# Tap weights turned by TensorE instead of recomputed, and turned windows of x read from DRAM

## The chip, the cores and the metric

The kernel runs on one core of one Trainium2 chip. The metric is the device time of one execution in microseconds (us), and the median of several executions is compared. TensorE is called PE, VectorE DVE, ScalarE ACT, GpSimd POOL, and SP is the engine whose queue starts most transfers.

## The reference

A layer of sampled attention on an image of 16 by 16 pixels, 2 images, 64 channels, 4 heads, and behind it an ordinary attention and a gated feed-forward layer over the 256 pixels as tokens. In the first layer each head has 4 directions of 8 steps, so 32 sampling points per pixel, at offsets that are the same for every pixel:

```
avg  = x.mean(axis=(2, 3));  dirs = (avg @ dir_W.T + dir_b), each scaled to unit length
off  = dirs * linspace(-0.5, 0.5, 8)                      # 4 heads x 32 points
sK, sV = bilinear(K at base + off), bilinear(V at base + off), clipped at the border
attn = softmax(q . sK * SCALE);  o = sum(attn * sV)
gn   = group norm of o over each head;  x = Wo @ (gn * gn_w + gn_b) + bo + x
# then: t = t + attention(ln(t));   t = t + gated feed-forward(ln(t)) for the 127 best tokens of an image
```

## The kernel before, in words

All points of a pixel lie within 4 pixels of it. The image is cut into 32 blocks of 2 by 4 pixels; a block and its surroundings make a window of 10 by 12 = 120 cells, cut out of a padded x (`xp`) into `xw` by eight copies (units of four windows) that DVE, ACT and POOL share. A block has 8 places (pixels), and for each place the bilinear weight of a cell is hat_x times hat_y of its distance to the sampling point: `taps[cell, place, point]`, 120 by 8 by 256 (2 images x 4 heads x 32 points). The weights of a place are those of place 0 shifted by a fixed number of cells, `SHIFT`.

The stages, in order: (1) `wqk`, the product of Wq and Wk by head, times x gives `qk`, copied by DVE (image 0) and ACT (image 1); beside it the directions: a sum over x, a product, then on DVE `dirs`, `dirs2`, `norm` (two steps), on ACT `lnorm` and `rnorm`, on DVE `unit` and `offs`. (2) `g`, the products of the windows with `qk`, eight units of 8 products each (L426), copied out in turn by DVE and ACT. (3) `taps`: ACT makes dist_x and hat_x for four columns (L726, L729), DVE away_y, dist_y, nhat_y for two rows and then eight products (L909). (4) sampled scores (L439) in two halves of four places, softmax on DVE and ACT, `pr`; PE turns `pr` (L459), and DVE and ACT copy it into `prblk` (L950, L743), two heads each. (5) window weights `wf` (L473) for eight places from `prblk` and `taps_t`, the turned taps of place 0 padded on both sides; copied out in turn by ACT and DVE. (6) averages (L508) of the turned windows `xwt` with `wf`, four units; `ox` copies; outputs (L520) by `wv_heads`. (7) group norm: statistics, a product with `head_mean` (L541), `oc`, `wo_s`, then the centre product (L546). (8) the attention over tokens and the feed-forward layer, which the change leaves as they are.

`xwt` is made by PE: 32 transposes of windows (L408), spread over the program in eight groups, each copied out of PSUM by ACT (L708).

A product of f32 words stands in the trace as two records, a transpose as one. The order on each engine is written out by hand, and semaphores join the engines. SP starts four loads and the two stores, ACT three loads. Where PE would be idle, it runs products of 512 columns on a zero tile (`keep_busy`, L377). The places named `xw_copy`, `qk_copy`, `g_copy`, `shifted_copy`, `w_copy` and `patches` below are helpers for one unit of the stage.

Of the kernel before, what the change touches and what calls it, by code (L numbers as in the profile page):

```python
# [32 lines left out]
ALU = mybir.AluOpType  # L33
# [7 lines left out]
P = H * W  # L41
BH = B * HEADS
KEYS = STRIPS * STEPS
REACH = 4
# [41 lines left out]
def program(nc, x_d, xp_d, qk_d, mid_d, l0_d, l1_d, ffn_d, out_d):  # L86
    ctx = ExitStack()
    with ctx:
# [37 lines left out]
        dist_x = sb("dist_x", [128, BJ, BH * KEYS])  # L126
        away_y = sb("away_y", [128, BI, BH * KEYS])
        dist_y = sb("dist_y", [128, BI, BH * KEYS])
        hat_x = sb("hat_x", [128, BJ, BH * KEYS])
        nhat_y = sb("nhat_y", [128, BI, BH * KEYS])  # L130
# [9 lines left out]
        prblk = sb("prblk", [128, B, PLACES, BLOCKS, HEADS])  # L140
# [57 lines left out]
        away_ready, disty_ready, haty_ready, taps_ready = sem("away_ready"), sem("disty_ready"), sem("haty_ready"), sem("taps_ready")  # L198
# [6 lines left out]
        xwt_done, xwt_ready, wv_zeroed, wv_ready = sem("xwt_done"), sem("xwt_ready"), sem("wv_zeroed"), sem("wv_ready")  # L205
# [24 lines left out]
        s_ps, prt_ps, tapst_ps = (bank[1], bank[2]), (bank[1], bank[2]), bank[3]  # L230
        W_BANK = (0, 6, 7, 1, 0, 6, 7, 1)
        XWT_BANK = (7, 0, 4, 5, 4, 7, 3, 5)
        OX_BANK, o_ps = (1, 2, 4, 3), (bank[5], bank[6])
        cwo_ps = bank[3]
# [11 lines left out]
        XW_ON_POOL, XW_ON_ACT, XW_ON_DVE = (5, 6, 7), (1, 3), (0, 2, 4)  # L246
# [49 lines left out]
        def w_copy_aps(s):  # L296
            return (wf[:, :, s, :].rearrange("p k (b h) -> p b k h", b=B),
                    bank[W_BANK[s]][0:WIN, 0:P].rearrange("p (b k h) -> p b k h", b=B, h=HEADS))

# [27 lines left out]
        def _(pool):  # L327
# [10 lines left out]
            pool.wait_ge(xp_loaded, 16)  # L338
            for bi in XW_ON_POOL:
                pool.tensor_copy(*xw_copy_aps(bi)).then_inc(xw_pool, 1)  # L340

            pool.memset(prblk[:, :, :, :, :], 0.0).then_inc(pr_zeroed, 1)

# [6 lines left out]

            pool.wait_ge(l0_loaded, 16)
            pool.tensor_scalar(wo_gn[:, 1, :], field("l0", "wo"), field("l0", "gn_w"), None, ALU.mult).then_inc(wo_gn_ready, 1)
            pool.wait_ge(x_loaded, 16)
            pool.wait_ge(wo_bias_ready, 1)
            pool.tensor_scalar(xb[:, :], x[:, :], wo_bias[:, :], None, ALU.add).then_inc(xb_ready, 1)  # L355
# [15 lines left out]
        def _(pe):  # L371
# [20 lines left out]
            for h in range(HEADS):  # L392
                mm(bank[QK_BANK[h]][:, 0:P], wqk[:, h, :], x[:, :], start=True, stop=True).then_inc(qk_done, 1)
                if h == 1:
# [9 lines left out]
            def turned_windows(n):  # L404

                wait_windows(pe, n)
                for m in range(NJ):
                    last = pe.transpose(bank[XWT_BANK[n]][0:WIN, 128 * m:128 * m + 128], window(NJ * n + m), eye[:, :])  # L408
                last.then_inc(xwt_done, 1)

            pe.wait_ge(eye_ready, 1)
            turned_windows(0)
            turned_windows(1)


            pe.wait_ge(qk_act, HEADS)
            pe.wait_ge(qk_dve, HEADS)
            pe.wait_ge(dirs_ready, 1)
            for u in range(BLOCKS // GB):
# [9 lines left out]
            wait_units(pe, 5, G_ON_ACT, 8, g_act, g_dve)  # L429
            turned_windows(2)  # L430
            keep_busy(2, bank[1])
# [765 lines left out]
```

## Time and profile before

| | |
|---|---|
| median of 3 runs | 66.01 us (65.71 to 66.42) |
| the profiled execution | 66.15 us, of which 64.4 us are its span |
| PE busy | 52.8 us, 82% |
| DVE busy | 39.6 us, 62% |
| ACT busy | 32.4 us, 50% |
| POOL busy | 10.5 us, 16% |
| read from HBM | 1.75 MB |

The span runs from the first to the last instruction; the other 1.75 us lie around it. A busy PE includes the products on the zero tile. Starts are us from the span's start.

### The profile page before, as it was taken

What the parts mean: (1) busy time and instruction counts of PE and PEld (TensorE: products, weight loads), DVE (VectorE), ACT (ScalarE), POOL (GpSimd) and SP (SyncE); (2) the same over time, 40 slices, a digit from 0 to 9 for tenths busy, and PEclk for the clock granted to TensorE, in tenths of its full rate; (3) what the DMA queues carried; (4) which work ended last, traced back from release to release, by engine and by line L of the source; (5) the groups of instructions that cost most, each with busy time, mean ns of one, the idle gap of its engine ahead of it and who ended that gap; (6) DMA issues with size and microseconds to landing.
All of it is one profiled execution on the core that took longest, in us unless ns stands there. A gap on an engine that the chain in (4) does not pass through costs nothing.

```text
span 64.4 us, 1982 instructions
## 1 busy us (share of the span) xinstructions
PE 52.8 (82%) x829; PEld 38.6 (60%) x829; DVE 39.6 (62%) x113; ACT 32.4 (50%) x73; POOL 10.5 (16%) x27
## 2 busy tenths in 40 slices
PE   4999938792869858999996958799989999769940
PEld 1336827591569656869974725365547979336730
DVE  2804998999999968452131640553996307699870
ACT  2402963799953999960202053342022948359800
POOL 5700999400000320000000000000000000453000
DMA  0989400000000000000000000000000000000002
GB/s 0 253 278 360 189 7 0 0 10 0 0 10 0 0 5 0 0 10 0 0 10 0 0 0 0 0 0 5 10 0 0 0 0 10 0 0 0 0 0 82
DMA packets 1240, 2.00 MB, mean 31 GB/s; under 512 B 144, under 2 KB 720, under 8 KB 1232
## 3 DMA queue, kind: packets, MB, share of 16 engines
q1 hardware_dynamic: 800, 1.35, 6.0%
q10 hardware_dynamic: 432, 0.53, 2.7%
q8 instruction: 6, 0.10, 0.6%
q14 instruction: 2, 0.02, 0.1%
HBM read 1.75 MB, written 0.13 MB: 29 GB/s over the span
## 4 chain that ended last, share of the span: by engine, by line
PE 44%; ACT 19%; DVE 17%; DMA 8%; issue 5%; POOL 2%; SPq 1%; DVEq 0%; ACTq 0%; POOLq 0%
DMA xp<-x_padded 8%; PE psum L508 6%; PE psum L473 5%; PE psum L377 4%; PE psum L596 3%; PE psum L573 3%; PE psum L607 3%; ACT hat_x L729 3%; DVE taps L909 3%; ACT dist_x L726 3%; DVE qk L854 3%; ACT xwt L708 2%; PE psum L631 2%; ACT prblk L743 2%; PE psum L520 2%
## 5 line engine op out<-in xcount | busy, mean ns | idle before, releaser
L377 PE MATMUL psum<-idle_bf 128*128 128x512 bf16 (+1 forms) x33 | 10.7, 431 | 0.9 <-POOL idle_bf L328 0.9
L360 POOL TENSOR_SCALAR xn2t<-t,tmv,trstd 128x64 f32<-128x64 f32 x2 | 1.1, 577 | 32.7 <-ACT trstd L812 32.7
L377 PEld LDWEIGHTS psum<-idle_bf 128*128 128x128 bf16 x33 | 3.2, 111 | 5.2 <-issue 2.8
L426 PE MATMUL psum<-qk,xw 128*64 128x64 f32 (+1 forms) x128 | 4.5, 223 | 1.8 <-ACT qk L704 1.0
L1011 DVE TENSOR_REDUCE spread<-psum 128x2 f32<-128x512 f32 x8 | 4.9, 685 | 1.4 <-PE psum L573 1.4
L408 PE MATMUL psum<-eye,xw 128*120 128x128 f32 x32 | 4.3, 273 | 1.4 <-ACT g L721 1.4
L426 PEld LDWEIGHTS psum<-qk,xw 128*56 128x56 f32 (+1 forms) x128 | 4.0, 134 | 2.3 <-ACT qk L704 1.2
L805 ACT ACTIVATE pe<-psum 128x512 f32<-128x512 f32 x8 | 4.1, 603 | 2.0 <-PE psum L596 2.0
L473 PE MATMUL psum<-prblk,taps_t 128*120 128x128 f32 x32 | 4.2, 279 | 0.9 <-ACT prblk L743 0.6
L473 PEld LDWEIGHTS psum<-prblk,taps_t 128*120 128x120 f32 x32 | 3.7, 183 | 1.5 <-DVE prblk L950 0.9
L408 PEld LDWEIGHTS psum<-eye,xw 128*120 128x120 f32 x32 | 3.6, 137 | 1.6 <-ACT g L721 1.5
L708 ACT ACTIVATE xwt<-psum 120x512 f32<-120x512 f32 x8 | 4.3, 596 | 0.0
L508 PEld LDWEIGHTS psum<-wf,xwt 120*64 120x64 f32 x128 | 3.9, 138 | 0.7 <-issue 0.7
L607 PEld LDWEIGHTS psum<-v,pe 128*64 128x64 f32 x128 | 3.9, 138 | 0.5 <-issue 0.3
L508 PE MATMUL psum<-wf,xwt 120*64 120x32 f32 x128 | 4.1, 223 | 0.0
L607 PE MATMUL psum<-v,pe 128*64 128x17 f32 x128 | 4.1, 211 | 0.0
L773 ACT ACTIVATE ox<-psum 128x256 f32<-128x256 f32 x2 | 0.8, 383 | 5.2 <-PE psum L508 5.2
L954 DVE COPY wf<-psum 120x256 f32<-120x256 f32 x4 | 1.7, 425 | 2.4 <-PE psum L473 2.4
L909 DVE SCALAR_TENSOR_TENSOR taps<-nhat_y,hat_x 128x256 f32<-128x256 f32 x8 | 2.9, 419 | 0.1
L743 ACT ACTIVATE prblk<-psum 32x256 f32<-32x256 f32 x4 | 2.5, 627 | 0.1
L355 POOL TENSOR_SCALAR xb<-x,wo_bias 128x256 f32<-128x256 f32 x1 | 0.9, 924 | 10.0 <-ACT wo_bias L758 10.0
L975 DVE COPY ox<-psum 128x256 f32<-128x256 f32 x2 | 0.8, 425 | 2.8 <-PE psum L508 2.8
(148 smaller groups left out, 107.7 us busy)
## 6 DMA issues: line engine op xcount, KB each, us to landing
pack_ffn<-pack_ffn_dram SPq DMA_DIRECT2D x1, 481.5 KB, 6.5
pack_l<-pack_l_dram SPq DMA_DIRECT2D x1, 322.0 KB, 5.7
xp<-x_padded SPq DMA_DIRECT2D x1, 288.0 KB, 5.1
pack_l<-pack_l_dram ACTq DMA_DIRECT2D x1, 257.0 KB, 5.4
pack_mid<-pack_mid_dram ACTq DMA_DIRECT2D x1, 135.5 KB, 2.6
x<-x_dram ACTq DMA_DIRECT2D x1, 128.0 KB, 2.5
out_dram<-fin SPq DMA_DIRECT2D x2, 64.0 KB, 1.6
pack_qk<-pack_qk_dram SPq DMA_DIRECT2D x1, 96.0 KB, 2.7
```

Of the source, the lines that this page charges most:

```text
L377: mm(free[:, 0:width], idle_bf[:, :].to_broadcast([128, 128]), idle_bf[:, :].to_broadcast([128, width]), start=True, stop=True)
L408: last = pe.transpose(bank[XWT_BANK[n]][0:WIN, 128 * m:128 * m + 128], window(NJ * n + m), eye[:, :])
L426: last = mm(bank[G_BANK[u]][part, PLACES * BH * m:PLACES * BH * (m + 1)], window(n)[:, part], qk[:, PLACES * n:PLACES * n + PLACES, :, :], ...
L473: last = mm(bank[W_BANK[s]][0:WIN, 128 * b:128 * b + 128], taps_t[:, b, PAD - SHIFT[s]:PAD - SHIFT[s] + WIN], prblk[:, b, s, :, :], start= ...
L508: last = mm(bank[OX_BANK[u]][part, PLACES * HEADS * m:PLACES * HEADS * (m + 1)], xwt[:, n, part], wf[:, n, :, own], start=True, stop=True)
L573: last = mm(bank[S1_BANK[b][h]][:, P * s:P * s + P], qx[lane, b, 128 * s:128 * s + 128], kx[lane, b, :], start=True, stop=True)
L607: last = mm(o1_ps[b][part, at:at + HD + 1], pe1[:, HEADS * b + h, tc, 128 * s + 64 * j:128 * s + 64 * j + 64], v1[:, tc, HEADS * b + h, :] ...
L708: act.activation(xwt[:, NJ * n:NJ * n + NJ, :].rearrange("p m c -> p (m c)"), bank[XWT_BANK[n]][0:WIN, :], ACT.Copy).then_inc(xwt_ready, 1)
L743: act.activation(*prblk_aps(half, h), ACT.Copy).then_inc(prblk_act, 1)
L805: act.activation(pe1[:, HEADS * b + h, :, :].rearrange("p c t -> p (c t)"), bank[ST_BANK[b][h]][:, :], ACT.Exp, scale=SCALE).then_inc(pe1_ ...
L909: dve.scalar_tensor_tensor(out=taps[:, di, dj, :], in0=nhat_y[:, di, :], scalar=-1.0, in1=hat_x[:, dj, :], op0=ALU.mult, op1=ALU.mult).the ...
L1011: dve.tensor_reduce(spread[:, b, :, h, HD], bank[S1_BANK[b][h]][:, :].rearrange("p (s t) -> p s t", s=2), AX.X, ALU.max).then_inc(max_read ...
```

## The change

Four things change together.

- Taps: only place 0 is computed (one dist_x, dist_y, hat_x on ACT, one nhat_y and one product on DVE). PE turns it (`turned_taps`), ACT copies it into the padded `taps_t`, and PE turns seven shifted views of `taps_t` back (`shifted_taps`) into the taps of places 1 to 7, copied out by DVE and ACT in four pieces (`shifted_copy`). These stand between the units of `g`.
- Turned windows: the host lays `x_turned` out in DRAM, and SP loads `xwt` in eight transfers of 120 x 512 words, each behind a wait on a step of PE. The transposes L408 and the copies L708 go. The loads of the packs l1 and ffn move behind them on SP.
- Layout of `prblk`: heads before blocks, so that its copies write 32 words in a row instead of single words 16 bytes apart; the `wf` copies now read PSUM with a step of 32 words.
- Order: POOL does its memsets and the `wv_heads` copies before its window copies, which are four now; `qk` copies and the steps of the directions change places on DVE and ACT; the bias products (`cwo`) move from the scores to just before the averages; averages 3 comes before outputs 0; the product with `head_mean` comes before the transposes of `xb`; `wo_gn` and `xb` move from POOL to ACT, and one `wo_s` from ACT to DVE.

```diff
-        XW_ON_POOL, XW_ON_ACT, XW_ON_DVE = (5, 6, 7), (1, 3), (0, 2, 4)
+        XW_ON_POOL, XW_ON_ACT, XW_ON_DVE = (1, 5, 6, 7), (3,), (0, 2, 4)
...
-            return (prblk[rows, :, places, :, h].rearrange("p b s k -> p b (s k)"),
-                    prt_ps[half][rows, 0:P].rearrange("p (b m) -> p b m", b=B))
+            return (prblk[rows, :, places, h, :],
+                    prt_ps[half][rows, 0:P].rearrange("p (b s k) -> p b s k", b=B, k=BLOCKS))
...
+            def load_turned(n):
+                sync.dma_start(xwt[:, NJ * n:NJ * n + NJ, :].rearrange("p n c -> p (n c)"),
+                               turned_d[:, NJ * 128 * n:NJ * 128 * (n + 1)]).then_inc(turned_loaded[n], 16)
+
+            for n in range(4):
+                sync.wait_ge(g_done, 2 * n + 1)
+                load_turned(n)
+            for half in range(2):
+                sync.wait_ge(s_done, half + 1)
+                load_turned(4 + half)
+            sync.wait_ge(prt_done, 1)
+            load_turned(6)
+            sync.wait_ge(w_done, 1)
+            load_turned(7)
+            sync.wait_ge(w_done, 3)
+            sync.dma_start(packs["l1"][:, :], l1_d).then_inc(l1_loaded, 16)
+            sync.wait_ge(ox_done, 1)
             sync.dma_start(packs["ffn"][:, :], ffn_d).then_inc(ffn_loaded, 16)
...
+            def shifted_taps(i):
+
+                places, ps = SHIFTED[i]
+                for n, s in enumerate(places):
+                    for b in range(B):
+                        last = pe.transpose(ps[0:WIN, P * n + 128 * b:P * n + 128 * b + 128],
+                                            taps_t[:, b, PAD - SHIFT[s]:PAD - SHIFT[s] + WIN], eye[:, :])
+                last.then_inc(shifted_done, 1)
+
+            pe.wait_ge(qk_act, HEADS)
+            pe.wait_ge(qk_dve, HEADS)
+            pe.wait_ge(dirs_ready, 1)
+            patches(0)
+            patches(1)
+            patches(2)
+            patches(3)
+            turned_taps()
+            patches(4)
+            pe.wait_ge(tapst_ready, 1)
+            shifted_taps(0)
+            patches(5)
+            shifted_taps(1)
+            patches(6)
+            pe.wait_ge(shifted_dve, 1)
+            shifted_taps(2)
+            patches(7)
+            pe.wait_ge(shifted_act, 1)
+            shifted_taps(3)
...
+            averages(3)
             pe.wait_ge(wv_ready, 1)
             outputs(0)
-            keep_busy(1, bank[0])
-            averages(3)
             outputs(1)
```

On DVE, from the sum over x to the offsets. Before (`norm` is the squared length, whose second step is TENSOR_SCALAR):

```order
L848 TENSOR_REDUCE xsum<-x 128x1
L850 COPY xw<-xp 128x480
L854 COPY qk<-psum 64x256 x2
L861 SCALAR_TENSOR_TENSOR dirs<-psum,pack_mid 128x64
L864 TENSOR_TENSOR dirs<-dirs 128x64
L854 COPY qk<-psum 64x256
L867 TENSOR_TENSOR norm<-dirs 128x32
L854 COPY qk<-psum 64x256
L871 TENSOR_SCALAR norm<-norm 128x32
L874 COPY xw<-xp 128x480
L883 TENSOR_TENSOR unit<-dirs,rnorm 128x64
L887 TENSOR_TENSOR offs<-unit,pack_mid 128x256 x2
```

And with the change:

```order
L865 TENSOR_REDUCE xsum<-x 128x1
L867 COPY xw<-xp 128x480
L885 SCALAR_TENSOR_TENSOR dirs<-psum,pack_mid 128x64
L888 TENSOR_TENSOR dirs<-dirs 128x64
L890 TENSOR_TENSOR norm<-dirs 128x32
L892 TENSOR_SCALAR norm<-norm 128x32
L871 COPY qk<-psum 64x256 x2
L898 TENSOR_TENSOR unit<-dirs,rnorm 128x64
L901 TENSOR_TENSOR offs<-unit,pack_mid 128x256
L871 COPY qk<-psum 64x256 x2
L901 TENSOR_TENSOR offs<-unit,pack_mid 128x256
L867 COPY xw<-xp 128x480
```

All four `qk` copies moved behind the steps of the directions, two of them between the two offsets.

On PE, from the scores to the averages, after the change (L499 are window weights, L518 and L519 the bias products, L530 the averages, L542 the outputs):

```order
L475 MATMUL psum<-taps,g 32x32 x64
L392 MATMUL psum<-idle_bf 128x512 x6
L487 MATMUL psum<-eye,pr 128x128 x2
L392 MATMUL psum<-idle_bf 128x512 x3
L499 MATMUL psum<-prblk,taps_t 120x128 x4
L487 MATMUL psum<-eye,pr 128x128 x2
L499 MATMUL psum<-prblk,taps_t 120x128 x12
L518 MATMUL psum<-pack_l 128x128
L519 MATMUL psum<-pack_l 128x1
L530 MATMUL psum<-wf,xwt 64x32 x64
L542 MATMUL psum<-ox,wv_heads 32x128 x16
```

Before, the same stretch also held the 20 window transposes L408 of groups 3 to 7, and the averages were cut by outputs 0 and one product on the zero tile.

On POOL, the copies ahead of the last norm, after the change (`spread` is the last tile that stands before them in both):

```order
L360 MEMSET spread 128x512
L361 MEMSET prblk 128x2048
L362 MEMSET wv_heads 128x512
L366 COPY wv_heads<-pack_mid 128x2x16 x4
L370 COPY xw<-xp 128x480 x4
L375 TENSOR_SCALAR xn2t<-t,tmv,trstd 128x64 x2
```

Before, the window copies (three) came directly behind `spread`, and `wo_gn` and `xb` behind the `wv_heads` copies.

## Rows read from the trace of the kernel before

**Rows 1.** The chain that ended last, in order of time: start us, us, what.

```profile
1.33 5.13 DMA xp<-x_padded
...
16.89 1.78 DVE taps L909 x5
```

**Rows 2.** Timeline of DVE: start, us, engine, line, operation, tiles, shapes, count.

```profile
5.28 0.40 DVE L848 TENSOR_REDUCE xsum<-x 128x1 f32<-128x256 f32 x1
6.81 1.09 DVE L854 COPY qk<-psum 64x256 f32<-64x256 f32 x2
7.98 0.48 DVE L864 TENSOR_TENSOR dirs<-dirs 128x64 f32<-128x64 f32 x1
8.84 0.18 DVE L867 TENSOR_TENSOR norm<-dirs 128x32 f32<-128x32 f32 x1
9.37 1.26 DVE L871 TENSOR_SCALAR norm<-norm 128x32 f32<-128x32 f32 x1
11.19 0.28 DVE L883 TENSOR_TENSOR unit<-dirs,rnorm 128x64 f32<-128x64 f32 x1 [0.31 <-ACT rnorm L715]
11.51 0.84 DVE L887 TENSOR_TENSOR offs<-unit,pack_mid 128x256 f32<-128x256 f32 x2
```

**Rows 3.** Timeline of POOL, 6 to 11.5.

```profile
6.51 1.88 POOL L340 COPY xw<-xp 128x480 f32<-128x480 f32 x3 [3.71 <-DMA xp<-x_padded]
8.34 1.80 POOL L342 MEMSET prblk<- 128x2048 f32 x1
10.08 0.52 POOL L344 MEMSET wv_heads<- 128x512 f32 x1
10.66 0.73 POOL L348 COPY wv_heads<-pack_mid 128x32 f32<-128x32 f32 x4
```

**Rows 4.** Timeline of all engines, 9.4 to 19, cut to the weights, patches and scores.

```profile
11.06 0.59 ACT L717 ACTIVATE xw<-xp 128x480 f32<-128x480 f32 x1
12.05 0.51 ACT L726 ACTIVATE dist_x<-offs,pack_mid 128x256 f32<-128x256 f32 x1 [0.40 <-DVE offs L887]
12.82 2.05 PE L426 MATMUL psum<-qk,xw 128*64 128x64 f32 x64 [0.43 <-DVE xw L874]
18.57 0.42 DVE L927 TENSOR_REDUCE smax<-psum 128x8 f32<-128x256 f32 x1
18.71 0.76 PE L439 MATMUL psum<-taps,g 120*32 120x32 f32 x64 [0.50 <-DVE taps L909]
```

**Rows 5.** Timeline of ACT, 20.5 to 28.5: copies around the window weights.

```profile
21.84 1.28 ACT L743 ACTIVATE prblk<-psum 32x256 f32<-32x256 f32 x2
23.14 1.58 ACT L708 ACTIVATE xwt<-psum 120x512 f32<-120x512 f32 x3
25.02 1.28 ACT L743 ACTIVATE prblk<-psum 32x256 f32<-32x256 f32 x2
```

**Rows 6.** Groups by form: DVE's copies of `g`: count, busy us, mean ns, idle before.

```profile
L878 DVE COPY g<-psum 120x256 f32<-120x256 f32 x4 | 1.7, 418 | 0.0
```

**Rows 7.** Timeline of PE and ACT from 18 on, cut to the sum's terms.

```profile
19.40 0.49 PE L448 MATMUL psum<-pack_l 128*128 128x128 f32 x2
23.27 1.10 PE L473 MATMUL psum<-prblk,taps_t 128*120 128x128 f32 x8 [0.65 <-ACT prblk L743]
26.40 1.98 PE L473 MATMUL psum<-prblk,taps_t 128*120 128x128 f32 x16
28.99 2.99 PE L508 MATMUL psum<-wf,xwt 120*64 120x32 f32 x96
33.98 0.38 ACT L773 ACTIVATE ox<-psum 128x256 f32<-128x256 f32 x1 [2.51 <-PE psum L508]
34.51 0.64 PE L520 MATMUL psum<-ox,wv_heads 128*32 128x128 f32 x16 [0.57 <-ACT ox L773]
```

**Rows 8.** Stretches: bounds, length, PE, PEld, DVE, ACT, POOL busy, granted clock, DMA.

```profile
14.90:16.30 1.40, 0.02 (x1) 0.06 (x2) 1.40 (x5) 1.37 (x4) 0.00 (x0) 1.00 0.00 0
```

**Rows 9.** The page's DMA issues: KB each, median us to landing.

```profile
pack_ffn<-pack_ffn_dram SPq DMA_DIRECT2D x1, 481.5 KB, 6.5
```

More of the change, by code:

```diff
@@ L125, in program @@
         offs = sb("offs", [128, 2, BH * STRIPS, STEPS])
[L126 to L130, printed above, removed]
+        dist_x = sb("dist_x", [128, BH * KEYS])
+        dist_y = sb("dist_y", [128, BH * KEYS])
+        hat_x = sb("hat_x", [128, BH * KEYS])
+        nhat_y = sb("nhat_y", [128, BH * KEYS])
         taps = sb("taps", [128, BI, BJ, BH * KEYS])
@@ L349, in _ @@
             last.then_inc(wv_ready, 1)
[L351 to L355, printed above, removed]
+            pool.wait_ge(xp_loaded, 16)
+            for bi in XW_ON_POOL:
+                pool.tensor_copy(*xw_copy_aps(bi)).then_inc(xw_pool, 1)
             pool.wait_ge(t2_ready, 1)
@@ L402, in window, with patches @@
                 return xw[:, n, :, :].rearrange("p r w -> p (r w)")
[L404 to L419, printed above, removed]
+            keep_busy(5, bank[0])
+            def patches(u):
                 wait_windows(pe, u)
@@ L428, in _, with turned_taps @@
                 last.then_inc(g_done, 1)
[L429 to L431 removed]
+            def turned_taps():
+                pe.wait_ge(eye_ready, 1)
+                pe.wait_ge(tap_ready, 1)
+                for b in range(B):
+                    last = pe.transpose(tapst_ps[:, 128 * b:128 * b + NT], taps[0:NT, 0, 0, 128 * b:128 * b + 128], eye[0:NT, 0:NT])
+                last.then_inc(tapst_done, 1)
+            def shifted_taps(i):
+                places, ps = SHIFTED[i]
+                for n, s in enumerate(places):
+                    for b in range(B):
+                        last = pe.transpose(ps[0:WIN, P * n + 128 * b:P * n + 128 * b + 128],
[20 more added lines that the diff above has]
+            shifted_taps(3)
             def sampled_scores(half):
[L435 removed]
+                pe.wait_ge(shifted_dve, half + 1)
+                pe.wait_ge(shifted_act, half + 1)
                 for n in range(BH):
@@ L445, in _ @@
             sampled_scores(1)
-            pe.wait_ge(l0_loaded, 16)
-            mm(cwo_ps[:, 256:384], field("l0", "wo_out"), field("l0", "center"), start=True, stop=True)
-            mm(cwo_ps[:, 384:385], field("l0", "wo"), field("l0", "gn_b"), start=True, stop=True).then_inc(cwo_done, 1)
-            for b in range(B):
-                last = pe.transpose(tapst_ps[:, 128 * b:128 * b + NT], taps[0:NT, 0, 0, 128 * b:128 * b + 128], eye[0:NT, 0:NT])
-            last.then_inc(tapst_done, 1)
             def turned_probabilities(half):
@@ L778, in _ @@
             act.activation(grstd[:, :], glnv[:, :], ACT.Exp, scale=-0.5).then_inc(grstd_ready, 1)
-            act.wait_ge(cwo_ready, 1)
-            act.wait_ge(grstd_ready, 1)
-            act.activation(wo_s[:, 0, :], wo_gn[:, 0, :], ACT.Copy, scale=grstd[:, :]).then_inc(cwo_s_ready, 1)
             act.wait_ge(center_done, 1)
@@ L1168 @@
         wk_heads[HD * h:HD * (h + 1), h] = l0["Wk"][HD * h:HD * (h + 1)]
+    padded = np.pad(a["x"], ((0, 0), (0, 0), (REACH, REACH), (REACH, REACH)), mode="edge").reshape(128, HP, WP)
+    windows = np.stack([padded[:, BI * i:BI * i + WI, BJ * j:BJ * j + WJ].reshape(128, WIN) for i in range(NI) for j in range(NJ)], axis=1)
     arrays = {
```

213 lines of the change are left out of this document (102 added, 111 removed).

## The prediction

> **What bounds the kernel now.** I read the chain of waits first, in order of time. It begins with the load of the padded x, issued at 1.33 and waited for 5.13 us, and in the front it changes engine every half microsecond: DVE, ACT, PE. Its longest run on one engine there is five tap products, 1.78 us [rows 1]. So up to the scores the bound is the number of small steps on DVE and ACT, not PE. Then I read DVE's and POOL's timelines against each other [rows 2, 3]: the reader is to see one step that is far too long. The second norm step works on 32 words and takes 1.26 us, where the step before it, also on 32 words, took 0.18. It begins at 9.37 and ends at 10.63, just as POOL's second memset ends (10.08 + 0.52 = 10.60). Third, the timelines of ACT and PE around the window weights [rows 5, 7]: three copies of turned windows (1.58 us) stand between ACT's two pairs of prblk copies. Last, the tail of the averages [rows 7]: the last ox copy at 33.98 delays the outputs at 34.51, with PE doing nothing useful meanwhile.
>
> **The front, up to the scores.** Gone are, on ACT, three dist_x and three hat_x, about 0.5 each [rows 4]; on DVE, seven of the eight tap products (the last five 1.78 [rows 1]) and the two-row steps; on PE, 12 window transposes ahead of the scores. What takes their place is a chain that starts at the norm, and I follow it.
>
> The norm: before, it is ready at 10.63. In the new order the two qk copies ahead of dirs2 are gone, so dirs2 can begin at 7.98 - 1.09 = 6.9 [rows 2], and the load of xp should be in before that, as fewer bytes are asked for at once (an estimate: between 4.8 and 6.46, and only a later one would matter). With nothing in the way the norm would be ready at 6.9 + 0.6 = 7.5 (three steps of about 0.2 [rows 2]). But POOL is in the way. It was idle from 2.80 (6.51 - 3.71 [rows 3]); now it runs prblk's memset, 1.80, wv_heads', 0.52, its four copies, 0.73, and then four window copies at 1.88 / 3 = 0.63 each, without a pause: until 2.80 + 1.80 + 0.52 + 0.73 + 2.51 = 8.35. By the norm step of rows 2, which sat through two POOL memsets, the new one sits until 8.35 too and is ready at about 8.6. I take 8.6; the ends are 7.5 and, should the first window copy on DVE itself be held until 8.35 and everything follow it (0.25 for the rest of the copy, then four steps of about 0.2), 9.4.
>
> The Trainium skill (SBUF — State Buffer, Who interferes with whom) says that a VectorE copy or tensor-scalar step between SBUF tiles, or a step with two SBUF inputs, and a GpSimd instruction take one port pair as an exclusive lock, and the second to come waits until the first is finished. Here that speaks against the change, for it puts four POOL copies beside the norm's steps. The trace agrees that there is a wait, but the norm step in it sat through two instructions (9.37 to 10.63) and not to the end of the first at 10.14. By the rule each of the three steps would wait for at most one copy, and the norm would be ready at 6.9 + 3 x 0.63 + 0.2, no later than 9.0 and more likely 8.4: 0.2 less in the sum than I take.
>
> From the norm: two qk copies 1.09, unit 0.28, an offset 0.42, two qk copies 1.09, the other offset 0.42 [rows 2]: 3.3, so 11.9. Then ACT: dist_y 0.51, hat_x 0.51, its window copy 0.59 [rows 4]: 13.4, overlaps taken off against handovers. That copy is what the fourth unit of patches waits for; the first three, 0.51 each (2.05 for four [rows 4]), have room from 11.5, when all qk copies are out. The tap product and two g copies on DVE lie beside this. From 13.4 PE has five units, 2.56, and two plus 14 transposes at 0.124 (1.98 for 16 records of that shape [rows 7]), 1.98: 17.95. The copies of the shifted taps lie beside PE, one unit later, except the last pair on ACT, g 0.4 and shifted taps about 0.53 (1.58 / 3 [rows 5]). The first scores then run from about 18.05 to 18.85 and the maximum starts at 18.87, before at 18.57 [rows 4]: **+0.3**. So the front gives nothing; what it saves in tap steps, it spends on the qk copies that now stand on the chain and on PE's transposes.
>
> **The softmax to the averages.** From the maximum to the first prblk copies nothing changes: 21.84 - 18.57 = 3.27. A prblk copy of 256 words takes 0.64 (1.28 for two [rows 5]), a copy of as many words with runs of four words 0.42 [rows 6]. The new layout writes runs of 32, so I take 0.42; at worst 0.64 stays. Two at a time, twice: 2 x -0.44. The first pair makes the first window weights start at 23.27 + 0.3 - 0.44 = 23.13. From there to the fifth weights took 26.40 - 23.27 = 3.13 [rows 7]: two weights, the turn, ACT's last window copy, which let its second prblk pair start only at 25.02 [rows 5], and transposes behind weights 3. Now two weights 1.0, the turn 0.4, the pair 0.84 and handovers 0.1: 2.35, so 25.48. That is **-0.9** against 26.40, the +0.3 included. The wf copies read PSUM with a step of 128 bytes; the g copies read with a step of 256 and cost 0.42 [rows 6], so nothing is added. From the fifth weights to the averages 2.59 passed (1.98 of weights, zero products behind it); now the bias products stand there, two records of 0.49 and two small ones [rows 7], about 0.6: also 2.58, no change. The bias products are no longer hidden behind the softmax; what hid there before is exposed now where zero products stood.
>
> **Averages and outputs.** Before: 28.99 to 34.51 + 0.64 = 35.15, so 6.16. After: four units of 2.99 / 3, 3.99, the last ox copy 0.38, handovers 0.19, outputs 0.64 [rows 7]; outputs 0 hide the copy. 5.2: **-0.95**. ACT's wo_gn, two more steps and xb, some 1.5 us, come after the wf copies and are cover for averages 0 and 1: without that cover the first ACT ox copy would be late. Four transpose records of xb, about 0.5, leave the place ahead of the head_mean product, and a wo_s step leaves ACT: between 0 and -0.5, **-0.2** taken, as that product also waits for DVE's statistics.
>
> **The transfers.** Eight of 245 KB, the last issued after the first weights (23.6). Even the slowest row, 481 KB in 6.5 us with all else in flight [rows 9], would bring it by 30.1, and it is asked for at 28.1 + 3.5 = 31.6. The packs l1 and ffn are issued near 25 and 29 and asked for beyond 40. They cost nothing, nor do their issues: SP has no other work, and what is queued behind a wait on SP is the next load alone.
>
> Sum: -0.9 - 0.95 - 0.2 = -2.05 against the profiled run's 66.15 (span 64.4), so 64.1; the median lies 0.14 under that run: **64.0**.
>
> **Rivals.**
> 1. POOL holds DVE harder: the first window copy on DVE waits for POOL's whole chain. For it: the norm step in rows 2. Against it: the load may come while POOL is still in its short wv copies. Norm at 9.4: +0.85, 64.9.
> 2. POOL does not hold DVE: copies may leave gaps where memsets did not. Norm at 7.5: -1.1, 62.9.
> 3. The prblk copies stay at 0.64, as they cover 32 partitions and not 120: +0.88, 64.9.
> 4. The alternation of PE and copies from 13.4 on misses its cover: three handovers (turned taps, shifted pieces 0 and 1), each 0.3 late: +0.9, 64.9.
> 5. Slower: PE's clock. After qk and five zero products PE has nothing from about 8.9 to 11.5, 2.6 us. The longest such pause before is in the stretch 14.90 to 16.30, PE busy 0.02 of 1.40, granted clock 1.00, the upper level, 2.4 GHz [rows 8]. If the clock drops to 1.2 GHz in the longer pause and stays there, the 4.5 us of patches and transposes take up to 9: +4.5, 68.5. It makes the kernel slower once more than 2.0 of those 4.5 are lost. No row shows such a drop.
> 6. The transfers land too late, all eight behind each other from 12 on: only if one took more than 8 us. 67 or so.
>
> **How the numbers follow.** Forecast 0.45, rivals in order 0.15, 0.10, 0.08, 0.12, 0.08, 0.02. The forecast's own range is 63.4 to 64.6. The range for 8 in 10 takes in rivals 1 to 4 and the smaller terms' ends, 62.6 to 65.6; left out are 5, 6 and three of rivals 1, 3, 4 at once. One per cent, 0.66 us, is about what a measurement here tells from no change. Faster by that, under 65.35: 0.45 + 0.10 and nearly all of 1, 3, 4, which together can reach it: 0.84. Within it 0.07, slower 0.09.
>
> **What would show it.** In the profile after: the second norm step ending at about 8.6 with POOL's fourth window copy just done; the fourth unit of patches starting at 13.4 behind ACT's copy; the maximum at 18.9; prblk copies of 0.42; the fifth weights at 25.5; averages and outputs in 5.2; no wait for a turned load; granted clock 1.00 throughout. It is wrong if the front ends later than 19.7, or if the averages wait for a load.

## The result, and the profile after

The changed kernel took **63.65 us** (median of 4 executions, 63.44 to 64.91) beside 66.22 for the kernel before on the same chip (65.71 to 66.71): ratio 0.964, 95% interval 0.956 to 0.972. Medians here are over all executions of a kernel; ratios leave out those more than 1.5% above its fastest, so the two need not move alike.

The profiled execution took 64.91 (span 63.1). Of its page, the busy times and the loads:

```profile
PE 55.6 (88%) x818; PEld 38.8 (61%) x818; DVE 35.5 (56%) x106; ACT 27.0 (43%) x62; POOL 9.5 (15%) x26
...
xwt<-x_turned SPq DMA_DIRECT2D x8, 240.0 KB, 2.9
```

TensorE was busy 82% before, now 88%. The group of the products of x with `wqk` (count, busy us, mean ns), here and in a second profile of the changed kernel (`again`):

```profile
L408 PE MATMUL psum<-x,wqk 128*128 128x256 f32 x8 | 3.9, 648 | 0.0
...
L408 PE MATMUL psum<-x,wqk 128*128 128x256 f32 x8 | 2.1, 386 | 0.0
```

Those eight products took 648 ns each here, 386 in the kernel before and 386 in `again`, where TensorE was busy 85%. So the longer time does not come with the change each time, and `again` is the trace to hold against the one before. DVE's timeline in it, and POOL's:

```profile
7.01 0.23 DVE L888 TENSOR_TENSOR dirs<-dirs 128x64 f32<-128x64 f32 x1
7.27 0.45 DVE L890 TENSOR_TENSOR norm<-dirs 128x32 f32<-128x32 f32 x1
7.75 0.49 DVE L892 TENSOR_SCALAR norm<-norm 128x32 f32<-128x32 f32 x1
8.16 1.06 DVE L871 COPY qk<-psum 64x256 f32<-64x256 f32 x2
9.07 0.20 DVE L898 TENSOR_TENSOR unit<-dirs,rnorm 128x64 f32<-128x64 f32 x1
...
6.49 1.19 POOL L370 COPY xw<-xp 128x480 f32<-128x480 f32 x2
5.72 2.49 POOL L370 COPY xw<-xp 128x480 f32<-128x480 f32 x4
```

Each of POOL's two last lines is a group; the first covers the second and third of the four copies and ends with the third at 7.68 (6.49 + 1.19), the second covers all four and ends at 8.21. The two norm steps end at 7.72 and 8.24. So DVE waited for the copy in progress, twice, and no longer: the norm is ready at 8.24, before at 10.63 [rows 2]. The chain of waits of the same execution (start, us, what), where the fourth unit begins:

```profile
10.81 1.58 PE psum L428 x47
12.39 0.10 issue
12.50 0.66 PE psum L428 x16
```

TensorE's timeline from the turned taps to the scores:

```profile
13.09 0.40 PE L436 MATMUL psum<-eye,taps 108*128 108x108 f32 x2
13.42 0.68 PE L428 MATMUL psum<-qk,xw 128*64 128x64 f32 x16
14.03 0.44 PE L444 MATMUL psum<-eye,taps_t 128*120 128x128 f32 x2
14.40 0.68 PE L428 MATMUL psum<-qk,xw 128*64 128x64 f32 x16
15.01 0.65 PE L444 MATMUL psum<-eye,taps_t 128*120 128x128 f32 x4
15.59 0.68 PE L428 MATMUL psum<-qk,xw 128*64 128x64 f32 x16
...
18.01 1.56 PE L475 MATMUL psum<-taps,g 120*32 120x32 f32 x128
```

The first three units fill TensorE from 10.81 to 12.39, so the fourth, which starts at 12.50, is held by no more than 0.10 behind them; the scores come 5.51 us after it. From start to start a single unit lies 0.61 before what follows (13.42 to 14.03), two transposes 0.37 (14.03 to 14.40), four 0.58 (15.01 to 15.59). Further on, the answers to [rows 4, 5, 7]:

```profile
18.80 0.42 DVE L931 TENSOR_REDUCE smax<-psum 128x8 f32<-128x256 f32 x1 [0.89 <-PE psum L475]
...
22.08 0.78 ACT L769 ACTIVATE prblk<-psum 32x256 f32<-32x256 f32 x2 [0.71 <-PE psum L487]
...
23.01 1.14 PE L499 MATMUL psum<-prblk,taps_t 128*120 128x128 f32 x8 [0.37 <-DVE prblk L954]
...
25.43 2.01 PE L499 MATMUL psum<-prblk,taps_t 128*120 128x128 f32 x16 [0.19 <-DVE prblk L954]
...
28.00 3.92 PE L530 MATMUL psum<-wf,xwt 120*64 120x32 f32 x128 [0.22 <-issue]
31.86 1.28 PE L542 MATMUL psum<-ox,wv_heads 128*32 128x128 f32 x32
...
34.04 0.38 PE L558 MATMUL psum<-gmv,pack_l 128*128 128x2 f32 x2 [0.28 <-DVE gmv L987]
```

| us from the start | before | predicted | `again` |
|---|---|---|---|
| norm ready | 10.63 | 8.6 | 8.24 |
| fourth unit of patches | | 13.4 | 12.50 |
| from there to the scores | | 4.65 | 5.51 |
| maximum starts | 18.57 | 18.87 | 18.80 |
| first, fifth window weights | 23.27, 26.40 | 23.13, 25.48 | 23.01, 25.43 |
| averages start | 28.99 | 28.06 | 28.00 |
| averages and outputs | 6.16 | 5.2 | 5.14 |
| span | 64.4 | 62.35 | 62.3 |

The gain, as this pair shows it: nothing up to the maximum (+0.23), 1.2 between it and the fifth weights, none to the averages (2.57 after the fifth weights, 2.59 before), 1.0 in averages and outputs, 0.1 behind them. The sum comes out where the prediction put it; inside the front two errors cancel.

### The profile page after: what moved, and what is told of

Same layout as the page of the kernel before. It is cut to its first block, busy times and chain, and to the rows that moved or that the text cites. A ratio compares the mean times of both kernels' runs of the same rounds, so it can differ in the third digit from the quotient of the medians.

```text
span 63.1 us, 1939 instructions
## 1 busy us (share of the span) xinstructions
PE 55.6 (88%) x818; PEld 38.8 (61%) x818; DVE 35.5 (56%) x106; ACT 27.0 (43%) x62; POOL 9.5 (15%) x26
## 4 chain that ended last, share of the span: by engine, by line
PE 70%; DVE 15%; ACT 5%; issue 4%; POOL 2%; DVEq 0%; POOLq 0%
PE psum L392 11%; PE psum L428 7%; PE psum L530 7%; PE psum L408 6%; PE psum L499 5%; PE psum L615 4%; PE psum L592 4%; PE psum L444 3%; PE psum L626 3%; DVE prblk L954 3%; PE psum L650 2%; PE psum L542 2%; PE psum L401 2%; POOL xn2t L375 2%; PE psum L660 2%
## 5 line engine op out<-in xcount | busy, mean ns | idle before, releaser
L392 PE MATMUL psum<-idle_bf 128*128 128x512 bf16 (+1 forms) x40 | 13.0, 440 | 1.3 <-POOL idle_bf L351 0.9
L428 PEld LDWEIGHTS psum<-qk,xw 128*64 128x64 f32 (+1 forms) x128 | 4.2, 134 | 1.4 <-issue 0.7
L499 PE MATMUL psum<-prblk,taps_t 128*120 128x128 f32 x32 | 4.2, 279 | 0.6 <-DVE prblk L954 0.6
L499 PEld LDWEIGHTS psum<-prblk,taps_t 128*120 128x120 f32 x32 | 3.7, 183 | 1.3 <-DVE prblk L954 1.3
L530 PE MATMUL psum<-wf,xwt 120*64 120x32 f32 x128 | 4.1, 223 | 0.3 <-issue 0.2
L530 PEld LDWEIGHTS psum<-wf,xwt 120*64 120x64 f32 x128 | 3.9, 138 | 0.4 <-issue 0.4
L408 PE MATMUL psum<-x,wqk 128*128 128x256 f32 x8 | 3.9, 648 | 0.0
L721 ACT ACTIVATE qk<-psum 64x256 f32<-64x256 f32 x4 | 2.4, 629 | 2.5 <-PE psum L408 2.5
L408 PEld LDWEIGHTS psum<-x,wqk 128*128 128x128 f32 x8 | 2.6, 336 | 0.7 <-issue 0.3
L879 DVE COPY taps<-psum 120x256 f32<-120x256 f32 (+1 forms) x2 | 1.1, 558 | 2.7 <-PE psum L444 2.7
L615 PE MATMUL psum<-qm,kx 32*128 32x256 f32 x32 | 2.3, 400 | 0.3 <-ACT qm L818 0.3
L725 ACT ACTIVATE g<-psum 120x256 f32<-120x256 f32 x4 | 1.5, 382 | 2.2 <-PE psum L428 2.2
L858 DVE MEMSET qk<- 128x2048 f32 x1 | 1.8, 1765 | 1.2 <-PEq L1199 1.2
L370 POOL COPY xw<-xp 128x480 f32<-128x480 f32 x4 | 2.4, 643 | 0.2 <-DMA xp<-x_padded 0.2
```

Source lines behind the costliest of these rows:

```text
L392: mm(free[:, 0:width], idle_bf[:, :].to_broadcast([128, 128]), idle_bf[:, :].to_broadcast([128, width]), start=True, stop=True)
L428: last = mm(bank[G_BANK[u]][part, PLACES * BH * m:PLACES * BH * (m + 1)], window(n)[:, part], qk[:, PLACES * n:PLACES * n + PLACES, :, :], ...
L499: last = mm(bank[W_BANK[s]][0:WIN, 128 * b:128 * b + 128], taps_t[:, b, PAD - SHIFT[s]:PAD - SHIFT[s] + WIN], prblk[:, b, s, :, :], start= ...
L530: last = mm(bank[OX_BANK[u]][part, PLACES * HEADS * m:PLACES * HEADS * (m + 1)], xwt[:, n, part], wf[:, n, :, own], start=True, stop=True)
L615: last = mm(bank[ST_BANK[b][h]][:, P * tc:P * tc + P], kx[lane, b, 128 * tc:128 * tc + 128], qm[lane, b, :], start=True, stop=True)
L721: act.activation(*qk_copy_aps(h, 1), ACT.Copy).then_inc(qk_act, 1)
```

## The experiments

Ratios are to the kernel before, run beside each kernel on the same chip. Names with b_ are the kernel before with one part of the change; names with a_ are the changed kernel with one part altered.

**The changed kernel again.** 

> The changed kernel itself once more. In its first profile the eight products of x with wqk took 648 ns each where they took 386 in the kernel before, as if TensorE ran at its lower clock from 5.6 to 11 us. Theory: that is a state of this execution and not of the kernel; here they take about 390 ns, patches start near 10.5 and not at 11.4, the norm is ready at about 8.5 as POOL still holds it, and the time is 63.6 (ratio 0.96). Rival: the change itself (other work ahead of these products) keeps the clock low there each time; then 648 ns again, and the 1.3 us between 64.9 and 63.6 lie elsewhere.

Measured: 64.54 (63.93 to 65.36), ratio 0.985 (0.978 to 0.993), before 66.22; the trace is the one above. The first products took 386 ns, as the theory had it, but the time is 0.9 above the 63.6 that it named. The first products explain part of the spread from one execution to the next: in the profiles of the changed kernel and its variants the directions start at 7.54 to 7.58 where the eight products average 565 to 648 ns, at 7.24 where they average 434, and at 6.00 to 6.75 where they average 386 to 396. Every trace here shows the same course: the first six zero products of 512 columns take 627 to 630 ns each, later ones about 380, and the granted clock reads 1.00 on both sides. What differs is the moment of the change, from about 4.2 to 10.5 us in the changed kernel and its variants, and from about 4.3 to 9.7 in the kernel before and its variants (the 9.7 in `b_load`, below). Late changes occur on both sides.

**The loads alone.** In the kernel before, `turned_windows` and `xwt_copy` go and SP's eight loads come:

```diff
-            turned_windows(0)
-            turned_windows(1)
...
-            xwt_copy(0)
...
+            for n in range(4):
+                sync.wait_ge(g_done, 2 * n + 1)
+                load_turned(n)
```

> The kernel before with one part of the change alone: the turned windows are read from DRAM in eight transfers, and the 32 transposes and ACT's eight copies go. Theory (the chain sets the time, not the sums of busy time): only the three ACT copies ahead of the second prblk pair were on the chain, that pair starts at about 24.65 and not at 25.02, so -0.4 us, ratio 0.994. Rival: taking 4.3 us of copies from ACT and 4.3 us of transposes from PE pays widely, -1.2 us or more, ratio 0.98.

Measured: **slower**, 67.65 (66.62 to 68.18), ratio 1.028 (1.016 to 1.039, clear of no change though not of 2%). Both theories missed. A stretch of this trace (bounds, length, busy time of PE, PEld, DVE, ACT, POOL with counts, granted clock, DMA share, GB/s), and TensorE's timeline:

```profile
20.80:23.00 2.20, 0.44 (x2) 0.20 (x2) 2.07 (x8) 1.69 (x6) 0.54 (x1) 1.00 0.40 121
23.00:25.00 2.00, 1.15 (x5) 1.18 (x6) 1.01 (x2) 0.60 (x1) 0.38 (x1) 0.56 0.42 127
...
23.85 2.03 PE L476 MATMUL psum<-prblk,taps_t 128*120 128x128 f32 x8 [1.59 <-ACT prblk L731]
```

Without the window transposes TensorE ran 0.44 of the 2.20 us behind the scores, and then the granted clock fell: 0.56 over the next two us, and 0.50, its lower level of 1.2 GHz, from 24 to 26. The first window weights took 2.03 instead of 1.10 [rows 7], and from the maximum to the fifth weights passed 8.62 (19.08 to 27.70), before 7.83. Another 0.5 of this profile's distance lies ahead of the maximum (19.08, before 18.57), where the first products took 622 ns. The transposes that the change removes had been TensorE's work in the softmax. The next two kernels ask whether the zero products are what the change puts in their place.

**The loads with zero products in the places of the transposes.**

```diff
+            keep_busy(5, bank[0])
...
+            keep_busy(4, bank[4])
             turned_probabilities(0)
...
+            keep_busy(4, bank[4])
             window_weights(0)
```

> The kernel before with the turned windows loaded, and with zero products in the places of the removed transposes: five ahead of the patches, four behind the scores and four behind the turned probabilities. Theory: the slower time of the loads alone came from the granted clock alone; with TensorE kept running the clock stays 1.00, the window weights take 1.1 us again, and with ACT's third window copy gone from between its pairs of prblk copies the time is 0.3 to 0.8 below the kernel before, about 65.7. Rival: the loads themselves cost (transfers beside the softmax, or the front without transposes): the clock stays 1.00 and the time is still above the kernel before by 0.5 or more.

Measured: 66.66 (65.00 to 68.10), ratio 0.985 (0.978 to 0.991), before 66.46. In the profiled execution (65.86) the granted clock is 1.00 throughout and the weights are short again:

```profile
23.33 1.10 PE L476 MATMUL psum<-prblk,taps_t 128*120 128x128 f32 x8 [0.28 <-ACT prblk L733]
...
26.09 2.01 PE L476 MATMUL psum<-prblk,taps_t 128*120 128x128 f32 x16 [0.56 <-DVE prblk L935]
```

But of twelve executions seven had a mean granted clock of 0.974 or less and took 66.5 to 68.1; the other five had 1.00 and took 65.0 to 66.3. So the theory holds where the clock held, the rival's cost of the loads does not appear there, and these zero products did not hold the clock every time. From the maximum to the fifth weights passed 7.43 (18.66 to 26.09), before 7.83, so where the clock holds the loads are worth 0.4 in this stage, as the theory of the loads alone had it. The median of the five executions at 1.00 is 65.72, 0.7 below that of the kernel before at 1.00 (66.42).

**The changed kernel without its zero products in the softmax.**

```diff
-            keep_busy(4, bank[4])
-            pe.wait_ge(sc_ready, 2)
-            keep_busy(2, bank[4])
             turned_probabilities(0)
-            keep_busy(3, bank[4])
```

> The changed kernel without its nine zero products (4, 2 and 3 of 512 columns) between the scores and the first window weights. Theory, from the kernel before with the loads alone, where the granted clock fell to 0.56 after TensorE had stood nearly idle between scores and window weights: here too the granted clock falls at the window weights, the eight records of a window weight take up to 0.9 us more, and the time rises by 0.8 to 1.5. Rival: the clock fell there for another reason (the transposes of windows 7 that stood among the weights), and without the zero products the granted clock stays 1.00 and the time stays within 0.2.

Measured: 65.77 (65.00 to 66.74), ratio 0.986 (0.981 to 0.991). Two stretches, columns as above, the idle one behind the scores and that of the window weights:

```profile
19.18:21.15 1.97, 0.00 (x1) 0.01 (x1) 1.81 (x7) 0.83 (x2) 0.00 (x0) 1.00 0.39 123
...
22.60:29.00 6.40, 6.40 (x33) 6.40 (x34) 2.51 (x6) 1.96 (x6) 0.00 (x0) 0.55 0.37 117
```

Every one of the twelve executions had a mean clock between 0.947 and 0.973. In this one, at 0.947, the first weights to the averages took 7.30 (22.60 to 29.90), in `again` 4.99. The six executions near 0.973 have a median of 65.4 and the six at 0.947 one of 66.3, and the two executions of the changed kernel at 1.00 on the same chip (`again2`, below) took 64.39 and 64.72: 0.9 and 1.8 lost, where the theory had 0.8 to 1.5. Against all medians the loss is smaller, as the changed kernel loses the clock in some executions too: the gain over the kernel before is 0.7 here, 1.7 in `again` and 1.0 in `again2`. The zero products, five in the front and nine in the softmax, which the list of the change does not name, are part of what it gives, not padding.

**The layout of the probabilities alone, and taken out of the change.** The first is the kernel before with the new `prblk_aps` (and the tile and the `wf` copies' view to match), the second the changed kernel with the old.

```diff
-            return (prblk[rows, :, places, :, h].rearrange("p b s k -> p b (s k)"),
+            return (prblk[rows, :, places, h, :],
```

> The kernel before with the new layout of prblk alone. Theory: a prblk copy takes 0.42 and not 0.62, the first pair is 0.42 shorter and starts the window weights 0.42 earlier, the second is half hidden by the last window transposes: -0.45 us, ratio 0.993. Rival: the copies cover 32 partitions only and stay at 0.62: ratio 1.00. Second rival: the wf copies, which now read PSUM with a step of 128 bytes, become slower than 0.42 and eat it.

> The changed kernel with the block layout of the probabilities as before, so that a prblk copy writes single words 16 bytes apart. Theory of the prediction: two pairs of copies stand on the path and each is 0.20 to 0.25 longer on DVE and ACT; with the pairs' two copies in a row 0.4 to 0.5 each, so the first window weights start 0.45 later, the fifth 0.9 later, and the time is 0.7 to 1.0 above the changed kernel. Rival, from the layout alone in the kernel before, which gave only 0.3 to 0.5: the second pair is covered by the first two window weights, and the time is 0.3 to 0.5 above.

Measured: alone 65.72 (64.92 to 66.75), ratio 0.996 (0.990 to 1.002), medians 0.5 apart; in its trace the first weights come 0.51 and the fifth 0.66 sooner after the maximum than before. Taken out: 64.81 (64.20 to 66.12), ratio 0.974 (0.968 to 0.980), where the changed kernel beside it had 65.25 and 0.977: **the medians do not show the loss**. The traces do. The timeline of the changed kernel with the old layout, the scores, ACT's copies, the first and fifth weights:

```profile
17.35 1.56 PE L475 MATMUL psum<-taps,g 120*32 120x32 f32 x128
...
21.41 1.24 ACT L769 ACTIVATE prblk<-psum 32x256 f32<-32x256 f32 x2 [0.71 <-PE psum L487]
...
22.80 1.11 PE L499 MATMUL psum<-prblk,taps_t 128*120 128x128 f32 x8 [0.83 <-ACT prblk L769]
...
25.57 2.01 PE L499 MATMUL psum<-prblk,taps_t 128*120 128x128 f32 x16 [0.57 <-DVE prblk L954]
```

From the scores' start the first weights come 5.45 and the fifth 8.22 later; in `again` 5.00 and 7.42. So the layout is worth 0.45 and then 0.80, near the 0.88 of the prediction, and the rival's cover of the second pair is not there. With the 0.40 of the loads this makes up the 1.20 between the maximum and the fifth weights. This execution reached its scores 0.66 earlier than `again` did; such differences from one execution to the next, and the clock in the front (below), cover 0.8 in medians of six.

**The order at the end alone.** The kernel before with averages 3 ahead of outputs 0:

```diff
             averages(2)
+            averages(3)
             pe.wait_ge(wv_ready, 1)
             outputs(0)
-            keep_busy(1, bank[0])
-            averages(3)
             outputs(1)
```

> The kernel before with one reordering alone: averages 3 before outputs 0, and without the zero product between them. Theory: the last ox copy is hidden by outputs 0, averages to outputs take 5.2 and not 6.2 us: -0.9 us, ratio 0.986. Rival: PE then waits for the ox copy all the same, and only the zero product's 0.3 us are won, ratio 0.995.

Measured: 65.40 (64.86 to 65.88), ratio 0.993 (0.988 to 0.998), medians 0.8 apart; averages and outputs took 5.14 (28.87 to 34.01) instead of 6.16. In the trace this term stands by itself; of its 1.0 the medians show 0.8, the ratio 0.5 and no more than 0.8.

**TensorE's order in the front, in pairs.**

```diff
             patches(4)
+            patches(5)
             pe.wait_ge(tapst_ready, 1)
             shifted_taps(0)
-            patches(5)
             shifted_taps(1)
             patches(6)
+            patches(7)
             pe.wait_ge(shifted_dve, 1)
             shifted_taps(2)
-            patches(7)
```

> The changed kernel with TensorE's order in the front put in pairs: patches 4, 5, then shifted taps 0, 1, patches 6, 7, shifted taps 2, 3 (and the DVE copies in the same order). Theory: in the changed kernel each return from transposes to patches costs TensorE about 0.17 us in which it waits for nothing the profile shows; three returns become two (those before units 5 and 7 go, one before unit 6 stays), so the stage from the fourth unit's start to the scores takes about 5.2 instead of 5.5 us and the time falls by 0.3. Rival: the alternation hides the copies of the shifted taps, and without it the scores wait for the last pair of copies: no change or up to 0.5 later.

Measured: 64.35 (63.50 to 65.08), ratio 0.964 (0.956 to 0.971). TensorE's timeline:

```profile
13.69 0.41 PE L436 MATMUL psum<-eye,taps 108*128 108x108 f32 x2
14.02 1.15 PE L428 MATMUL psum<-qk,xw 128*64 128x64 f32 x32
15.10 0.87 PE L444 MATMUL psum<-eye,taps_t 128*120 128x128 f32 x6
15.90 1.15 PE L428 MATMUL psum<-qk,xw 128*64 128x64 f32 x32
16.98 1.09 PE L444 MATMUL psum<-eye,taps_t 128*120 128x128 f32 x8
18.00 1.60 PE L475 MATMUL psum<-taps,g 120*32 120x32 f32 x128
```

From the turned taps to the scores 4.31; in `again` 4.92, and 4.92 or 4.93 in five other profiles with the alternating order. Two units in a row take 1.08 and not 2 x 0.61, eight transposes 1.02 and not 2 x 0.58. Nine blocks became five: 0.61 / 4 = **0.15 us for each change between patches and transposes that went**. That is an average over four: against the prices of long rows the alternating order of `again` is 0.86 over for nine changes, 0.10 each. The theory's direction holds, and it named half the size; the rival's late copies do not show.

**POOL's last three window copies behind the norm.**

```diff
             for bi in XW_ON_POOL:
+                if bi == XW_ON_POOL[1]:
+                    pool.wait_ge(norm2_ready, 1)
                 pool.tensor_copy(*xw_copy_aps(bi)).then_inc(xw_pool, 1)
```

> The changed kernel with POOL's last three window copies waiting until the norm is ready. Theory: the second and third norm steps are held only by POOL's copies, each until the copy in progress ends; without them the norm is ready 0.5 to 0.6 us earlier (about 7.7 instead of 8.24), the fourth patches unit starts that much earlier, and the time falls by 0.5. Rival: the three copies then run beside the unit and offset steps on DVE, which read and write SBUF only, and hold those instead: the fourth unit starts no more than 0.2 earlier and the time stays within 0.2. Second rival: DVE is not what sets the fourth unit; it starts at 12.5 again though the norm is early.

Measured: 64.49 (63.29 to 65.32), ratio 0.955 (0.949 to 0.962); the median lies 1.97 below the kernel before, that of `again` 1.68. The six executions fall into two groups, near 63.5 and 65.3, at a granted clock of 0.996 to 1.00. The profiled one, of the upper group, goes over to the shorter products late, at about 9.4; whether the others do so early no trace shows, so the timeline has to decide. DVE's timeline, and POOL's copy in progress at that time:

```profile
8.29 0.18 DVE L894 TENSOR_SCALAR norm<-norm 128x32 f32<-128x32 f32 x1
...
9.61 0.64 DVE L900 TENSOR_TENSOR unit<-dirs,rnorm 128x64 f32<-128x64 f32 x1 [0.16 <-ACT rnorm L738]
...
9.59 0.59 POOL L372 COPY xw<-xp 128x480 f32<-128x480 f32 x1
```

The norm steps run free (0.93 from the directions' start to the norm, 1.49 in `again`), and now the unit step is held, 9.61 to 10.25, by the copy that ends at 10.18. From the directions to the unit's end 2.71, in `again` 2.52. The first rival: the wait moved to the unit step, and that stretch is no shorter. The `qk` copies, which read PSUM, ran beside POOL's copies at 8.38 unheld (1.07 for two).

**All loads at once.**

```diff
-            for n in range(4):
-                sync.wait_ge(g_done, 2 * n + 1)
+            for n in range(NI):
                 load_turned(n)
```

(and so for the rest and the two late packs). 

> The changed kernel with all eight turned loads and the two late packs issued at once behind the early ones, none waiting for a step of TensorE. Theory of the prediction, that the transfers are hidden: the early loads are ahead in the queue and the first turned window is asked for at 28, so the time stays within 0.3 of the changed kernel. Rival: the waits on TensorE's steps are what keeps the front's own loads (padded x, middle pack) fast; with some 2.7 MB more in flight the padded x or the first pack lands 1 to 2 us later, and the first window copies and the time with it: 0.8 to 2 slower than the changed kernel.

Measured: 65.16 (63.88 to 66.49), ratio 0.967 (0.960 to 0.975), the changed kernel beside it 65.25. Its DMA issues (KB each, median us to landing):

```profile
xwt<-x_turned SPq DMA_DIRECT2D x8, 240.0 KB, 6.7
...
xp<-x_padded SPq DMA_DIRECT2D x1, 288.0 KB, 3.9
```

Each turned load took 6.7 instead of 2.9, nobody waited for one, and the padded x came no later (3.9, in `again` 4.3). The waits on TensorE's steps are worth nothing here.

**The changed kernel once more, and a version with three edits in the front.** Beyond the pairs, ACT copies its window before `qk`, and POOL's copies are apart:

```diff
+                if bi == XW_ON_POOL[1]:
+                    pool.wait_ge(norm2_ready, 1)
+                if bi == XW_ON_POOL[2]:
+                    pool.wait_ge(offs_ready, 1)
+                if bi == XW_ON_POOL[3]:
+                    pool.wait_ge(tap_ready, 1)
```

> The changed kernel once more, as the measure for the other three of this call on the same chip: 64.0 to 64.6 us, about 1.7 below the kernel before.

> The changed kernel with three edits in the front: TensorE's patches and transposes in pairs; ACT's window copy ahead of its qk copies; and POOL's last three window copies apart, behind the norm, the first offset and the tap product, so that each runs beside DVE steps that read PSUM. Theory: pairing saves 0.55 in TensorE's stage, as 4 changes between patches and transposes at about 0.15 us fall away; the norm is ready about 0.5 earlier where the first products come early, and this time the unit and offset steps are not held in exchange (0.2 and 0.4 us each). Together 0.7 to 1.1 below the changed kernel, about 63.5. Rival: POOL's copies, however placed, hold some SBUF step of the chain for as long as they save, and only the pairing is left: 0.4 to 0.5 below the changed kernel.

Measured: the changed kernel 65.25 (64.39 to 65.75), ratio 0.977 (0.971 to 0.984); the version **62.91** (62.51 to 64.53), ratio 0.949 (0.944 to 0.955), so faster than both kernels. The changed kernel is 0.65 above the upper end that was expected of it. In the profile of the changed kernel here the clock fell in the front. Stretches, columns as above:

```profile
8.56:10.66 2.10, 0.01 (x2) 0.03 (x1) 2.06 (x7) 1.65 (x4) 0.00 (x0) 1.00 0.00 0
...
11.16:14.47 3.31, 3.31 (x57) 2.92 (x53) 1.79 (x5) 1.47 (x4) 0.00 (x0) 0.50 0.31 90
14.47:18.00 3.53, 3.53 (x65) 2.81 (x66) 0.82 (x3) 1.61 (x4) 0.00 (x0) 1.00 0.37 129
```

TensorE had no work from 8.56 to 10.66, went on with the patches, and within half a microsecond the granted clock was 0.50, until 14.47. From the patches' start to the scores 8.39, in `again`, after a pause of 1.74 and with the clock at 1.00, 7.20: the price is 1.2. Four of these six executions had a mean clock of 0.973, one of the six of `again`; this is the only one of them with a trace, so where the clock fell in the others is not shown. The version had none below 0.997, and its pause is 1.31 (8.58 to 9.89). The kernel before has such executions too, 3 of 23, 2 of 23 and 3 of 11 at 0.974; where in it the clock fell, no trace here shows. The version's timelines, DVE, POOL and PE:

```profile
6.26 0.23 DVE L891 SCALAR_TENSOR_TENSOR dirs<-psum,pack_mid 128x64 f32<-128x64 f32 x1
...
7.01 0.18 DVE L898 TENSOR_SCALAR norm<-norm 128x32 f32<-128x32 f32 x1
...
11.77 0.66 DVE L873 COPY xw<-xp 128x480 f32<-128x480 f32 x1
...
11.58 0.59 POOL L376 COPY xw<-xp 128x480 f32<-128x480 f32 x1 [1.98 <-DVE taps L921]
...
12.58 1.12 PE L434 MATMUL psum<-qk,xw 128*64 128x64 f32 x32 [0.30 <-DVE xw L873]
...
16.53 1.60 PE L481 MATMUL psum<-taps,g 120*32 120x32 f32 x128
```

From the directions' start to the scores 10.27 (6.26 to 16.53), in `again` 11.26 (6.75 to 18.01): 0.99, as the theory had it (0.7 to 1.1): 0.56 to the norm, 0.29 in the first four units, 0.27 from the turned taps on, less 0.13 because `lnorm` now waits for ACT's `qk` copies. Here the pairs gave half of the 0.55 that the theory had for them, as the fifth unit's wait (below) took the rest. The medians lie 2.34 apart; against the two executions of the changed kernel at 1.00 (64.39 and 64.72) it is 1.6 to 1.7, so the clock accounts for about 0.7, and what lies beyond the 0.99 is not broken down. POOL's last copy still holds DVE's window copy (0.66), and the fifth unit waits 0.30 for it; that copy placed later was not tried.

## Why the prediction was right, and where it was not

- **The norm, the mis-sized step.** Forecast 8.6, for I let the norm step sit through all of POOL's copies, as in [rows 2]. It was 8.24: each of the two steps waited for the copy in progress and went on at its end, 7.72 and 8.24 behind copies ending 7.68 and 8.21. I had weighed this, at 8.4, and set it behind the row. The Trainium skill (SBUF — State Buffer, Who interferes with whom) says that whichever of VectorE and GpSimd issues first has the shared port pair for the whole instruction and blocks the other; for a VectorE step with two SBUF inputs it says so only of GpSimd instructions that read SBUF, as these copies do. The trace of the changed kernel agrees, in the two steps above. Why the step of the kernel before sat through two memsets, past the end of the first at 10.14, no run here settles. Rivals 1 and 2, holding harder and not at all, both fall.
- **From the norm to the fourth unit, mis-sized.** Forecast 4.8 (8.6 to 13.4), measured 4.26. I summed printed durations of DVE's steps; in a row they overlap. Two `qk` copies read 1.06, and the unit step starts 0.91 after their start (8.16 to 9.07). That the fourth unit waits for ACT's copy and nothing else was right only by 0.10: the three units ahead of it end at 12.39.
- **TensorE's stage to the scores, mis-sized.** Forecast 4.65 with its handover, measured 5.51. I took unit and transpose prices from long rows of one kind (0.51, 0.124 [rows 4, 7]); the change mixes them, and each change of kind costs 0.10 to 0.15 (`a_grouped`). Rival 4 had the place and the size (+0.9), but by late copies, which are not the cause. These two errors, -0.9 and +0.86, cancel to the maximum at 18.80 against 18.87. That they cancel so well is luck, and that the front gave nothing was forecast for reasons that were partly wrong. No run takes the turned taps alone; what they give is read from these stages.
- **The softmax to the averages: right.** First weights 23.01 (23.13), fifth 25.43 (25.48), and 2.57 to the averages (2.58); layout 0.45 and 0.80 against 2 x 0.44, so rival 3 falls.
- **Averages and outputs: right**, 5.14 against 5.2, and alone in `b_tail` the same.
- **The mean product: half, and not there.** I took 0.2 and 0.1 came. From the outputs' end to the product 0.90, before 0.91: it waits for DVE's statistics with or without the transposes ahead of it. The 0.1 lies behind it, up to the centre product (34.04 to 35.98, before 36.06 to 38.10), the stretch in which one `wo_s` moved from ACT to DVE.
- **Transfers hidden: right**, even all at once.
- **The clock: wrong as put.** Rival 5 had the place (the pause ahead of the patches) but all or nothing at +4.5 and a chance of 0.08. In `again2` the clock came back after 3.3 us at 0.50 and the price is 1.2. It comes in some executions only: by the mean clock in one of six and in four of six. So "1.00 throughout" holds in two of the changed kernel's three profiles, and in the third the maximum starts at 19.85, past the 19.7 that I had named as a sign of being wrong. And one term was missing: the removed transposes had kept the clock up in the softmax. I costed their removal at nothing; without the zero products it costs 0.9 to 1.8 (`a_no_zero_mid`), and the loads alone are slower than before.
- **The time: right, the first figure closer than it should be.** Three sets of the changed kernel have medians of 63.65, 64.54 and 65.25, gains of 2.6, 1.7 and 1.0 where I had 2.0. All three lie in the range, but the ratio intervals of the first and the second do not meet, so how near the first came to 64.0 is in part luck.

When the first products go over from about 640 to 386 ns at a granted clock of 1.00, and why at 4.2 us in one execution and at 10.5 in another, no run here settles.

## What to carry to other kernels

Before work is taken off TensorE because another way to do it is free, ask what the engine does in that stretch instead: work that costs nothing may be what holds the clock. When two kinds of work are laced together on TensorE to hide copies, price the changes of kind too, and lace as coarsely as the copies allow. When a step is held by another engine's copies, delaying them moves the wait to a later step (`a_pool_later`); put them beside steps that read PSUM instead, such as the `qk` copies that ran unheld.

## What was not expected of the hardware

- TensorE loses 0.10 to 0.15 us at each change between products of f32 patches and transposes (4.31 against 4.92 us for the same work in five and in nine blocks).
- TensorE begins every trace here with zero products of 627 to 630 ns and goes over to about 380, between 4.2 and 10.5 us, while the granted clock reads 1.00 on both sides.
- One and the same kernel has executions at a granted clock of 1.00 throughout and others with 3.3 us at 0.50 behind a pause of TensorE.
- Copies of 32 x 256 words from PSUM take 611 ns on ACT and 598 on DVE when they write single words 16 bytes apart and 375 and 416 when they write 32 in a row; the `wf` copies that now read PSUM with a step of 32 words kept their 424.
